# Query rope rounds of five sets one slot further apart, in a fused attention and feed-forward block

### What is the reference?

```python
h = _layernorm(x) * (1 + ca) + sa
# attention of 16 heads over 2048 tokens, causal; nope 128, rope 64, value 128
q_c = _rmsnorm(x @ wq_down.T, q_norm_w)
q_nope = (q_c @ wq_up.T).reshape(bs, seq_len, H, NOPE)
q_pe = _apply_rope((q_c @ wq_rope.T).reshape(bs, seq_len, H, ROPE), cos, sin)
...
scores = jnp.einsum('bqhd,bkhd->bhqk', q, k) * scale
scores = jnp.where(causal[None, None], scores, -jnp.inf)
probs = jax.nn.softmax(scores)
out = jnp.einsum('bhqk,bkhv->bqhv', probs, v)
x = x + ga * (out.reshape(bs, seq_len, H * VD) @ wo.T)
h = _layernorm(x) * (1 + cb) + sb
x = x + gb * down(silu(gate(h)) * up(h))      # 704 hidden columns, quantised weights
```

### What was edited?

The divisor's numerator in the spacing of the rounds has 4 in place of 6. Four of the sets (windows of 13 or 14 slots) get a gap of 3 slots in place of 2, one (16 slots, slots 34 to 50) a gap of 4 in place of 3; the other sets keep their slots. In the set of slots 34 to 50 the rounds' additions stand in slots 35, 39, 43, 47 in place of 35, 38, 41, 44, and the last low part is in slot 48 in place of 45. In the other four (which start in slots 82, 102, 116 and 136) the last low part is in slots 79, 100, 113 and 134 in place of 76, 97, 110 and 131.

```diff
                 s, i = divmod(r, GH)
                 begins, ends = WINDOWS[s]
-                gap = min(4, max(2, (ends - begins - 6) // 3))
+                gap = min(4, max(2, (ends - begins - 4) // 3))
                 at = max(begins + 1 + gap * i, 4 + 3 * (r - GH))
                 return at - 4, at - 2, at, at + 1
```

### What does the profiler show before the change?

One profiled execution on the slowest core, in us unless ns is written; L12 is line 12 of the kernel. 1 busy time (PEld: TensorE's weight loads), 2 busy tenths in 40 slices (PEclk: granted clock), 3 DMA queues, 4 the chain that ended last, 5 costly groups with the idle time before them and its releaser, 6 DMA issues.

```text
span 1117.7 us, 16534 instructions
## 1 busy us (share of the span) xinstructions
PE 1023.1 (92%) x5504; PEld 665.5 (60%) x5504; DVE 856.7 (77%) x1341; ACT 763.4 (68%) x1220; POOL 807.8 (72%) x453
## 2 busy tenths in 40 slices
PE   5855999999999999999999999999799994899998
PEld 4734756555555555555465555655355542779887
DVE  5672898979888978989899989898589884553343
ACT  3333787868877977887788888888588775252242
POOL 3413288889799989898999999999689887440400
PEclk9986999999999999999999999999899996999999
DMA  9432111112121221212021111121612014420000
GB/s 291 159 130 83 47 48 43 49 41 64 51 56 32 60 70 42 65 40 71 18 60 37 53 30 58 44 64 41 196 41 63 26 44 156 133 76 19 20 10 29
DMA packets 83764, 74.30 MB, mean 66 GB/s; under 512 B 21184, under 2 KB 72128, under 8 KB 83424
## 3 DMA queue, kind: packets, MB, share of 16 engines
q1 hardware_dynamic: 82176, 71.27, 20.8%
q10 hardware_dynamic: 1120, 1.84, 0.5%
q0 software_dynamic: 384, 0.14, 0.1%
HBM read 41.23 MB, written 15.20 MB: 50 GB/s over the span
## 4 chain that ended last, share of the span: by engine, by line
PE 56%; POOL 14%; issue 5%; DVE 5%; DMA 5%; ACT 3%; SPq 2%; POOLq 0%; DVEq 0%; ACTq 0%
PE ps L1201 22%; PE ps L1238 15%; POOL acc L1479 10%; PE ps L389 6%; PE ps L332 3%; PE ps L407 3%; PE ps L1188 2%; PE ps L1228 2%; DVE top L1314 2%; PE ps L1217 2%; POOL QL L1463 2%; DMA Ls<-l_scratch 1%; DVE ring L1298 1%; DMA Qf<-RS 1%; ACT ring L1395 1%
## 5 line engine op out<-in xcount | busy, mean ns | idle before, releaser
L1479 POOL TENSOR_TENSOR acc<-acc,ring 128x1024 f32<-128x1024 f32 x210 | 503.2, 2396 | 37.1 <-ACT ring L1400 14.9
L1400 ACT ACTIVATE ring<-ring 128x1024 f32<-128x1024 f32 x272 | 288.6, 1063 | 98.8 <-DVE ring L1298 97.1
L1298 DVE TENSOR_TENSOR ring<-ring,ps 128x1024 f32<-128x1024 f32 x272 | 326.1, 1210 | 3.5
L1395 ACT ACTIVATE ring<-ps 128x512 f32<-128x512 f32 x544 | 296.2, 596 | 31.3 <-DVE top L1314 15.9
L1314 DVE TENSOR_TENSOR top<-ps,top 128x512 f32<-128x512 f32 x420 | 278.7, 688 | 33.4 <-PE ps L1201 21.0
L1238 PE MATMUL ps<-ring,KN 128*64 128x512 f32 x1088 | 269.1, 613 | 8.5 <-ACT Osb L1406 8.0
L1201 PE MATMUL ps<-QH,k_hi 128*128 128x512 f32 x544 | 240.8, 443 | 21.5 <-POOL QL L1463 12.4
L1201 PE MATMUL ps<-QL,k_hi 128*128 128x512 f32 x544 | 214.6, 395 | 0.0
L1201 PE MATMUL ps<-QH,k_lo 128*128 128x512 f32 x544 | 213.6, 393 | 0.0
L1201 PEld LDWEIGHTS ps<-QH,k_hi 128*128 128x128 f32 x544 | 103.0, 189 | 145.6 <-issue 74.0
L1238 PEld LDWEIGHTS ps<-ring,KN 128*64 128x64 f32 x1088 | 65.6, 137 | 121.1 <-issue 100.1
(11 more groups left out here) (179 smaller groups left out, 1269.4 us busy)
## 6 DMA issues: line engine op xcount, KB each, us to landing
XW<-XS SPq DMA_DIRECT2D x128, 64.0 KB, 1.9
Qf<-RS SPq DMA_DIRECT2D x128, 64.0 KB, 2.0
RB<-r_scratch SPq DMA_DIRECT2D x64, 128.0 KB, 2.9
o_scratch<-Osb SPq DMA_DIRECT2D x32, 256.0 KB, 2.2
outputs_first<-o_scratch SPq DMA_DIRECT2D x16, 512.0 KB, 7.0
X<-in_L_attn_x_dram SPq DMA_DIRECT2D x8, 512.0 KB, 9.0
QS<-qt_scratch SPq DMA_DIRECT2D x16, 256.0 KB, 3.1
RT<-in_rope_q_dram SPq DMA_DIRECT2D x16, 256.0 KB, 3.2
```

What stands on the lines that cost most here:

```text
L1298: v.tensor_tensor(piece, piece, ps[:, MB:MB + 2, :], ALU.subtract).then_inc(shifted, 1)
L1395: e.activation(ring[:, PLACE[n], o, :], ps[:, bank_of("score", n, o), :], ACT.Copy).then_inc(copied, 1)
L1400: e.activation(piece, piece, ACT.Exp, scale=SCALE).then_inc(probs_ready, 1)
L1479: e.tensor_tensor(a, before, ring[:, PLACE[m], :, :], ALU.add).then_inc(probs_summed, 1)
```

### How long did it take before?

| | |
|---|---|
| time, median of 3 runs | 1121.45 us (1119.11 to 1121.94) |
| the profiled execution, its own time | 1119.55 us |
| its span in the profile | 1117.7 us |
| TensorE busy | 1023.1 us (92%) |
| VectorE busy | 856.7 us (77%) |
| GpSimd busy | 807.8 us (72%) |
| ScalarE busy | 763.4 us (68%) |
| sums on GpSimd (L1479), 240 | 503.2 us + 71.8 us, 2.4 us each |
| low parts on GpSimd (L1463), 64 | 82.6 us, 1292 ns each |

### What did the forecast say?

TensorE was taken to set the pace, with GpSimd some slots behind and almost no slack. Losses of 3.8 + 1.6 less 0.9 us gave 4.5 us and a forecast of 1126 us, 8 times in 10 between 1119.5 and 1133.

### Faster or slower?

Slower: a run takes 0.99% more time than it did.

| | before | after |
|---|---|---|
| time, median of 5 runs | 1121.45 us (1119.11 to 1124.61) | 1132.58 us (1128.56 to 1135.07) |
| the profiled execution, its own time | 1119.55 us | 1129.75 us |
| its span | 1117.7 us | 1127.9 us |
| TensorE busy | 1023.1 us | 1027.6 us |
| GpSimd busy | 807.8 us | 807.4 us |

The changed kernel is slower: ratio 1.0099, 95% interval 1.0076 to 1.0122. The work is the same. TensorE's instructions are busy 4.5 us longer, that is, some of them ran slower, and the rest of the loss is standing.

A forecast was written before the change was run, and what follows sets the result against it.

The forecast's parts named there:

- the direction: Whole kernel: slower by over 0.3%, chance 0.55; within 0.3% 0.30, faster by over 0.3% 0.15.
- GpSimd behind, and no slack: First changed set: GpSimd, busy 90.90 of 98 us, follows TensorE some slots behind; under 1 us to spare before slot 50.
- When that low part would end: Last low part of the 16-slot set: behind three sums of about 7.5 us, it ends at about 236.4 us.
- What the wait would cost in the 16-slot set: Slots 50 to 51: slot 50 starts at 236.4 us, slot 51 at 241.6 against 237.81, about 3.8 us lost.
- 0.4 us for each of the four other sets: Starts of the other four changed sets: up to 1.5 us lost at slot 136; 0.4 us taken for each, 1.6 in all.
- 0.9 us given back: Later waits in the kernel: those that a less belated GpSimd saves give back about 0.9 us.
- The other side: Five windows: late ring copies vanish, TensorE gains some 4 us, for 1117.5 us; chance of faster by over 0.3% 0.15.

### Why the direction was right and the size too small

**The main cause.** A set of queries is made in four rounds, and its first scores wait for the last step of the last round, the low part on GpSimd. The change puts this step behind three more slots of GpSimd's sums, and GpSimd is up to four slots behind TensorE: in the kernel before it did the low part of slot 45 from 227.60 to 228.9 us, while TensorE began slot 49 at 228.00.
```profile
228.00 0.50 PE L1201 MATMUL ps<-QH,k_hi 128*128 128x512 f32 x1
```
The set's first scores then wait for the low part. Moving only the last round, and leaving the first three where they were, took 1133.75 us, as slow as the whole change (1132.58). Spreading the first three rounds of the set that starts in slot 50 (the 16-slot set) and leaving the last one took 1120.59 us against 1120.52 for the kernel before. With 29 of GpSimd's sums ahead of the late low parts cut to 2 of 512 columns, old and new slots took 1118.31 and 1118.26 us. So it is the place of the last round, and it costs because of GpSimd's backlog. A remainder stays without those sums: in the profiled executions with the sums cut, the 16-slot set still took 2.5 us longer with the new slots, though the totals did not differ. There ScalarE stood 2.77 us until the late round's data had been placed, and its copies of scores came late behind that.

**GpSimd behind, and no slack: right.** The forecast took GpSimd to be some slots behind TensorE with almost nothing to spare. In the kernel before, the low part of the 16-slot set ended at 228.9 us and the slot that needs it started at 229.78. GpSimd takes its work in order: after the change the high part that this low part needs was ready at 232.5 us, but the low part ran at 236.60, behind three sums of 7.39 us. The Trainium skill, "PSUM — Partial Sum Buffer", section "Engine vs sequencer instructions", says that the queues of ScalarE, VectorE and GpSimd are strictly first in, first out. The trace agrees with that: the low part had its input 4.1 us before it ran.

**When that low part would end: right.** The forecast counted three sums ahead of it and came to 236.4 us; it ended at 237.86, in an execution that ran 1.18 us late at that point, so 236.7 on the scale of the one before. The forecast left out the round's own addition (0.73 us), which now also stands ahead of the low part.

**What the wait would cost in the 16-slot set: too small, 3.8 us for 6.5.** The forecast let the stand end at 236.4 us and then gave 5.2 us from the first scores of slot 50 to those of slot 51 (scores 1.4, turn 1.0, projection 0.9, weighing 1.9). That stretch took 7.61 us, because much of it ran at the lower clock, which the forecast did not allow for. TensorE stood 2.66 us up to 233.04 and, after a few slow matmuls, 2.93 us up to 237.92; the granted clock was 0.66, 0.50 and 0.56 of full speed in the three 4 us pieces from 232 to 244 us. The scores' matmuls then started 0.43 us apart in place of 0.23, and the six of the slot, the turn and the projection took 2.72, 1.56 and 1.47 us. The 2.4 us above the forecast of this stretch and 0.3 us of later start make up the whole miss of 2.7 us. The Trainium skill, "TensorE: Matmul & The Clock Gate", section "Wait — 56ns, not 53.3ns?", gives 426.7 ns from start to start of 512 columns at 1.2 GHz and 215.7 at 2.4 GHz. The measured 0.43 us agrees with its figure at the lower level, and 0.23 us comes near the one at the upper level. The two stands have one source: ScalarE stood 4.61 us for the same late round, whose high part comes ahead of its copies of scores, so slot 49's second half got its bank late.

**0.4 us for each of the four other sets: too small, 1.6 us for 5.1.** The steps were 2.91, 0, 1.50 and 0.71 us. The forecast worked out one of the four sets, that of slot 136, at up to 1.5 us, put only sums ahead of the low part, and took 0.4 us for each without reading the other three. GpSimd's timeline after, at the sets of slots 82 and 116, has normalisations right ahead of it as well:
```profile
341.00 1.27 POOL L1484 TENSOR_TENSOR Osb<-Osb,RB 128x512 f32<-128x512 f32 x1 [1.27 <-DMA RB<-r_scratch]
342.23 1.26 POOL L1463 TENSOR_TENSOR QL<-Qf,QH 128x512 fp32r<-128x512 f32 x1
...
444.17 1.29 POOL L1484 TENSOR_TENSOR Osb<-Osb,RB 128x512 f32<-128x512 f32 x1
445.42 1.27 POOL L1463 TENSOR_TENSOR QL<-Qf,QH 128x512 fp32r<-128x512 f32 x1
```
The first of these stood 1.27 us for a DMA and took 1.27 us itself, and TensorE's stand there was 2.87 us; at the set of slot 116 it was 1.50 us. At the set of slot 102 nothing was lost. These normalisations could be read ahead of the change. In the kernel before, GpSimd and the first scores of slot 82 stood so:
```profile
329.22 1.30 POOL L1484 TENSOR_TENSOR Osb<-Osb,RB 128x512 f32<-128x512 f32 x1
330.47 2.41 POOL L1479 TENSOR_TENSOR acc<-acc,ring 128x1024 f32<-128x1024 f32 x1
334.32 1.29 POOL L1484 TENSOR_TENSOR Osb<-Osb,RB 128x512 f32<-128x512 f32 x1 [1.44 <-DMA RB<-r_scratch]
```
```profile
333.23 0.50 PE L1201 MATMUL ps<-QH,k_hi 128*128 128x512 f32 x1
```
A low part of 1.3 us behind the second normalisation would end at 336.9 us, 3.6 us late, where 2.91 were measured. The same reading gives more than was measured at the others too: 2.4 us for the set of slot 116, and 2.2 for that of slot 102. At the latter TensorE started 9.4 us later than in the kernel before (404.83 for 395.44 us), and GpSimd came to the same place in its queue only 5.4 us later (401.68 for 396.3), so GpSimd had caught up.

**0.9 us given back: 2.3 us measured**, between the steps. It hides part of the two misses above.

**The sum.** Forecast 3.8 + 1.6 - 0.9 = 4.5 us; measured in the profiled executions 6.5 + 5.1 - 2.3 = 9.3 us, and 1.2 us that they already differed by. The medians differ by 11.1 us, with an interval of 0.76% to 1.22%, so the forecast of the size was less than half of it. The direction held, for the reason that was given. That 1132.58 us still lies in the range of 1119.5 to 1133 owes more to the width of the range than to the sum: it is 0.4 us from its end.

**The other side, less crowded rounds that no longer delay the ring copies: it came in part and was outweighed.** TensorE's waits for those copies, other than the new one in slot 49, fell from 8.8 to 5.4 us in the profiled executions. Two of those before, in slots 77 and 112:
```profile
320.27 0.50 PE L1201 MATMUL ps<-QH,k_hi 128*128 128x512 f32 x1 [1.59 <-ACT ring L1395]
...
426.29 0.50 PE L1201 MATMUL ps<-QH,k_hi 128*128 128x512 f32 x1 [1.58 <-ACT ring L1395]
```
After the change the first is gone and the second is 1.06 us. (A third, 1.15 us in slot 50, went into the new stand there and is no gain.) They lie where most of the 2.3 us come back, between the set of slot 50 and that of slot 82 and ahead of that of slot 116. That this alone would make a kernel faster was not shown: spreading the first three rounds of the 16-slot set alone gained nothing.

### What carries over to other kernels?

Where engines go through the same slots at their own pace, a deadline in slots is only as good as the lag of the engine that meets it: read from its timeline when it does the step, and count all that its queue holds ahead of it, waits of that other work included. A step that sets the pace of another engine must stand as many slots ahead of its use as the slowest engine on its path lags: in the set of slot 50, with a lag of four slots, five slots ahead left 0.9 us to spare and two made TensorE stand. And a forecast of a new stand on TensorE should allow for the case that the work behind it runs at the lower clock.

### What did the runs show of the hardware?

The matmuls behind a stand of 2.66 us were slow from the first one on (0.64 us in place of 0.50), stayed slow over the next stand of 2.93 us, and were at full speed again for the weighing of the values at 243.67 us. A stand of 2.87 us, in the stretch from 340 to 348 us, left the granted clock at 1.00. With only the set that starts in slot 50 changed, the matmul behind a first stand of 2.53 us took 0.50 us, and those behind the second, of 3.69 us, 0.79 and 0.63. So stands of nearly the same length had two prices in these runs, and the length by itself did not tell which.
